# Masking the diagonal blocks after the exponential on GpSimd instead of before it on TensorE, in five attention turns

## What was changed

In turns 5 to 9 the "exp" groups no longer add the mask to the diagonal blocks by four matmuls each with `tri_k`. ScalarE exponentiates the unmasked scores, and GpSimd then overwrites with zero the elements of each diagonal block whose key lies after the query, in place in `pT`. A group takes one `affine_select`, or two where its diagonal blocks lie at two distances (the groups of key tiles 1 and 3): 28 in a turn, 24 over 256 elements per partition and 4 over 512. The pv products of these turns wait for the select in place of the exponential.

```diff
+SELECTED = range(A_TURNS + 5, A_TURNS + 10)
...
+        def diagonals(probs, parts):
+
+            cols = sorted(col for _, _, col in parts)
+            if cols[1] == 256:
+                return [probs.rearrange("p (x k) -> p x k", k=256)[:, :, 0:P]]
+            return [probs.rearrange("p (a c) -> p a c", a=2)[:, :, col:col + P] for col in cols if col < 512]
...
+                elif kind == "exp" and j in SELECTED:
+                    g, = at
+                    wait_read(pool, key)
+                    for diag in diagonals(pT[:, order.ring[key], :], FORMS[True].exp_groups[g]):
+                        last = nc.gpsimd.affine_select(out=diag, in_=diag, compare_op=ALU.is_ge, fill=0.0, base=0,
+                                                       pattern=[[0, diag.shape[1]], [1, P]], channel_multiplier=-1)
+                    last.then_inc(selected, 1)
...
-                    wait_read(pe, ("exp", j, form.pv_after(s, k)))
+                    if j in SELECTED:
+                        pe.wait_ge(selected, selects[j, form.pv_after(s, k)])
+                    else:
+                        wait_read(pe, ("exp", j, form.pv_after(s, k)))
...
-                    begun = set()
+                    begun, by_pool = set(), j in SELECTED
...
-                                         start=h % 2 not in begun, stop=False, skip_group_check=True)
+                                                start=h % 2 not in begun, stop=by_pool, skip_group_check=True)
...
-                    for half, bank in ((0, 0), (0, 1), (1, 0), (1, 1)):
+                    for half, bank in ((0, 0), (0, 1), (1, 0), (1, 1)) if not by_pool else ():
```

More of the change, by code:

```diff
@@ L645, in program @@
         pool_chain, rotated = sem("pool_chain"), sem("rotated")
+        selected = sem("selected")
         v_copied, split_done, stacked = sem("v_copied"), sem("split_done"), sem("stacked")
@@ L674, in wait_scattered @@
                 need(eng, scattered[k], 16 * ROUTE.before(x, k))
+        selects = {key[1:]: n + 1 for n, key in enumerate(key for key, _ in order.events
+                                                          if key[0] == "exp" and key[1] in SELECTED)}
+        def diagonals(probs, parts):
[3 more added lines that the diff above has]
+            return [probs.rearrange("p (a c) -> p a c", a=2)[:, :, col:col + P] for col in cols if col < 512]
         def tile_rows(n):
@@ L1100, in _ @@
                         pe.wait_ge(max_placed[g // form.exp_half], 32 * (j + 1))
-                    begun = set()
+                    begun, by_pool = set(), j in SELECTED
                     for h, k, col in form.exp_groups[g]:
                         n_q = len(form.askers(k)) * P
-                        nc.tensor.matmul(out[:, col:col + n_q], side(kT, j, h, SLOT, k * P, P),
-                                         side(qT, j, h, SLOT, k * P, n_q),
-                                         start=h % 2 not in begun, stop=False, skip_group_check=True)
+                        last = nc.tensor.matmul(out[:, col:col + n_q], side(kT, j, h, SLOT, k * P, P),
+                                                side(qT, j, h, SLOT, k * P, n_q),
+                                                start=h % 2 not in begun, stop=by_pool, skip_group_check=True)
                         begun.add(h % 2)
-                    for half, bank in ((0, 0), (0, 1), (1, 0), (1, 1)):
+                    for half, bank in ((0, 0), (0, 1), (1, 0), (1, 1)) if not by_pool else ():
                         some = slice(SLOT * bank, SLOT * bank + SLOT)
```

## The computation

```python
scores = jnp.einsum('bhqd,bhkd->bhqk', q_rot, k_rot) / jnp.float32(math.sqrt(dh))
scores = scores + decay_bias[None]
causal = jnp.tril(jnp.ones((n, n), dtype=bool))
scores = jnp.where(causal[None, None], scores, jnp.float32(-jnp.inf))
attn = jax.nn.softmax(scores, axis=-1)
out = jnp.einsum('bhqk,bhkd->bhqd', attn, v)
```

## Where the time went without the edit

| | |
|---|---|
| time, median of 3 runs | 1830.12 us (1829.41 to 1832.31) |
| the profiled execution: its time, its span | 1826.4 us, 1824.7 us |
| TensorE busy, share of the span | 1429.4 us, 78% |
| VectorE | 1032.4 us, 57% |
| GpSimd | 874.1 us, 48% |
| ScalarE | 722.2 us, 40% |
| mean granted TensorE clock, of full speed | 0.898 |
| exponentials (L981), whole span | 352, 1021 ns each |

### Profiler output for the unedited kernel

The page is one execution under the profiler, slowest core; times in us unless marked ns, Lnnn a source line. Parts: engine busy times, 40 slices in busy tenths (PEclk is TensorE's granted clock), DMA queues, the critical chain, the costliest instruction groups (busy, mean ns, idle before and its releaser), DMA issues.

```text
span 1824.7 us, 31960 instructions
## 1 busy us (share of the span) xinstructions
PE 1429.4 (78%) x12468; PEld 875.8 (48%) x12468; DVE 1032.4 (57%) x2063; ACT 722.2 (40%) x1013; POOL 874.1 (48%) x786
## 2 busy tenths in 40 slices
PE   4778597885638788988989888779979869996664
PEld 2446375654324444554544444445544435564553
DVE  4565635443387464646577776886646485523521
ACT  1232336222114343626355665445436243662111
POOL 3000346655443666656451122216676662765687
PEclk7779798898768899999999999999999989998787
DMA  4522244541431424424132122114243251443453
GB/s 98 161 71 60 76 100 105 129 120 40 101 72 49 105 62 94 105 37 109 30 68 60 54 60 59 31 36 121 49 102 95 44 102 19 96 94 77 91 114 61
DMA packets 165815, 143.87 MB, mean 79 GB/s; under 512 B 16865, under 2 KB 149154, under 8 KB 165666
## 3 DMA queue, kind: packets, MB, share of 16 engines
q1 hardware_dynamic: 120610, 108.24, 20.7%
q0 software_dynamic: 45056, 33.59, 12.9%
HBM read 73.28 MB, written 37.75 MB: 61 GB/s over the span
## 4 chain that ended last, share of the span: by engine, by line
PE 43%; DVE 20%; issue 15%; POOL 13%; ACT 4%; DMA 3%; SPq 2%; POOLq 0%; DVEq 0%; ACTq 0%
PE ps L1202 9%; PE ps L1056 6%; DVE s_mx L1460 6%; PE ps L1209 5%; PE ps L1170 4%; POOL s_xg L799 4%; POOL out L810 3%; PE ps L1086 3%; PE ps L1104 3%; PE ps L1177 2%; POOL x_from L810 2%; PE ps L1133 2%; ACT s_gel L973 2%; DVE s_pos L1380 2%; PE ps L1145 1%
## 5 line engine op out<-in xcount | busy, mean ns | idle before, releaser
L1460 DVE TENSOR_REDUCE s_mx<-ps 128x2 f32<-128x768 f32 (+3 forms) x384 | 428.8, 1129 | 172.8 <-PE ps L1094 168.1
L981 ACT ACTIVATE s_pT<-ps 128x1024 f32<-128x1024 f32 x352 | 346.5, 1021 | 116.2 <-PE ps L1113 111.1
L1202 PE MATMUL ps<-s_xgT,s_wexp 128*128 128x256 f32 (+1 forms) x768 | 274.8, 490 | 60.6 <-DVE s_eo L1499 24.6
L973 ACT ACTIVATE s_gel<-ps 128x512 f32<-128x512 f32 (+1 forms) x256 | 125.2, 490 | 453.3 <-PE ps L1202 336.9
L1484 DVE TENSOR_TENSOR s_hTe<-s_gel,ps 128x256 f32<-128x256 f32 (+1 forms) x192 | 97.4, 509 | 288.4 <-ACT s_gel L973 282.0
L810 POOL DMA_INDIRECT out<-s_eo,s_tokens x128 | 206.6, 1614 | 102.7 <-DVE s_eo L1499 66.5
L1086 PE MATMUL ps<-s_kT,s_qT 62*128 62x128 bf16 (+3 forms) x1280 | 153.8, 308 | 111.0 <-DVE s_mx L1460 40.3
L810 POOL DMA_INDIRECT x_from<-s_eo,s_tokens x96 | 156.1, 1626 | 142.0 <-DVE s_eo L1499 114.8
L1056 PE MATMUL ps<-s_pT,s_v 128*32 128x128 f32 (+3 forms) x2560 | 222.7, 437 | 0.2 <-ACT s_pT L981 0.2
L1202 PEld LDWEIGHTS ps<-s_xgT,s_wexp 128*128 128x128 f32 x768 | 143.9, 205 | 129.6 <-issue 57.9
L1104 PE MATMUL ps<-s_qT,s_kT 64*128 64x128 bf16 (+3 forms) x1280 | 143.5, 298 | 45.2 <-DVE s_mx L1460 29.7
(11 more groups left out here) (157 smaller groups left out, 2000.8 us busy)
## 6 DMA issues: line engine op xcount, KB each, us to landing
s_wexp<-w_exp SPq DMA_DIRECT2D x96, 384.0 KB
s_qT<-s_parts SPq DMA_DIRECT2D x120, 128.0 KB
s_kT<-s_parts SPq DMA_DIRECT2D x120, 128.0 KB
s_xm<-x SPq DMA_DIRECT2D x16, 256.0 KB, 3.2
xn_first<-s_m_xn SPq DMA_DIRECT2D x16, 256.0 KB
xn<-s_m_xn SPq DMA_DIRECT2D x16, 256.0 KB
out<-s_xm SPq DMA_DIRECT2D x16, 256.0 KB
x<-x SPq DMA_DIRECT2D x1, 3072.0 KB, 13.0
```

What stands on the lines that cost most here:

```text
L973: nc.scalar.activation(gel[:, nth % 2, 0:n_cols], slot(key)[:, 0:n_cols], ACT.Gelu)\
L981: last = nc.scalar.activation(pT[:, order.ring[key], :], here, ACT.Exp, scale=SCALE)
L1202: last = nc.tensor.matmul(out[:, N * part:N * part + n_cols], wexp[:, j % WEXP, part * FE + c * P:part * FE + (c + 1) * P], xgT[:, j % XGT ...
L1460: last = nc.vector.tensor_reduce(mx[:, t * H + h0:t * H + h0 + heads].rearrange("p (x a) -> p a x", a=2), here.rearrange("p (a x k) -> p a ...
```

## Timing with the edit

Run time went up by 1.1%.

The change makes the kernel slower: 1849.27 us in the median of 9 runs, against 1829.66 us of the kernel before in 10. The ratio is 1.0108 (95% interval 1.0087 to 1.0128), which is 20 us more, where 10 us less was forecast. The profiled execution after has a span of 1849.1 us.

A forecast was written before the change was run, and what follows sets the result against it. TensorE was taken to bound the five turns; 11 us won from the mask products, less 1 to 2 us for delays at GpSimd, gave 1820 us, between 1811 and 1829.

The forecast's parts named there:

- TensorE bounds the five turns: In the five turns TensorE is busy 226 of 263 us, so products taken from it there should shorten the turns.
- 60% of 19 us: Four mask products in each of 100 groups hold TensorE 19 us in five turns; 60%, 11 us, was let through.
- GpSimd has the room: 28 selects a turn on GpSimd, 18 us at 633 ns each, fit beside 9 us of other work in 53 us.
- The slack is tightest inside a burst of five exponentials: Between the third exponential's end and its pv: 0.78 us of slack against one select below 0.63 us.
- GpSimd's other waits: At the start of a turn, waits ordered before a select may hold up a few groups; within 1 to 2 us back.
- the allowance: The 1 to 2 us taken back from the gain for late selects and GpSimd's other waits.
- The strongest way to lose: Late selects make pv wait about 0.3 us in each of 100 groups, gain eaten: about 1842 us; slower: 0.12.

## Review

### Why the prediction was wrong

The main cause of the measured 20 us is the order of GpSimd's work. In each of the five turns the first product with the values (pv) waits for the select of the second exp group, and GpSimd, which takes its work in the order of its program, runs two 1 us powers for the row scales before that select. TensorE stands idle 2.2 us a turn, 11.0 us in all, just where its work is thin anyway, and it spends 65 us of the five turns at half clock, against 31 before. With these two powers moved behind the selects of the first two groups, and all else as in the change, the kernel took 1829.16 us against 1849.27, ratio to before 0.9989 (0.9967 to 1.0012); TensorE's wait fell to 0.9 us in all, and the granted clock of the five turns rose from 0.89 to 0.97. With only one power moved, the wait was 4.9 us and the time 1842.09, ratio 1.0085.

Point by point:

- *TensorE bounds the five turns, so taking products from it shortens them; 60% of 19 us gets through.* The sign was right, the size was not. With neither mask products nor selects the kernel gained 5.9 us (ratio 0.9968, 0.9942 to 0.9995), 31% of the 19. TensorE was busy 11.7 us less, and half of that came back as waiting. A busy share averages over a turn; in part of each of turns 5 to 8 VectorE runs without pause, and that part took 5.76 us with the mask products and without them.
- *GpSimd has the room: 18 us of selects a turn.* It has: the selects took 13 us a turn, and GpSimd was busy 119 of 286 us after the change. But room in the sum says nothing about when a result is there.
- *The slack is tightest inside a burst of five exponentials, 0.78 us, and suffices.* Right for that place: in the change the select there started at 985.88, took 0.41 us, and pv began at 986.35. It was the wrong place to look. The slack is smallest at the first pv of a turn, where GpSimd comes out of its rotation.
- *GpSimd's other waits, in order before a select, may hold up a few groups at the start of a turn; 1 to 2 us back for that and the rest.* This is the step that failed. The mechanism was named, but as a small sum for all five turns, where it is 2.2 us in each of them, before any effect of the clock. The trace of before had the number: GpSimd ran the two powers at 1008.81 and 1010.21, 1.01 us each, while the first pv began at 1010.18. Whoever puts a select behind the second power there, and a pv behind the select, moves that pv past 1011.2. The wait itself, 11.0 us for the five turns, is more than five times the allowance.
- *The strongest way to lose: selects end late, pv waits 0.3 us in each of 100 groups, 1842 us.* The right mechanism, spread wrongly: five waits of 2.2 us and not a hundred of 0.3. Its sum does not come out either: a hundred waits of 0.3 us are 30 us, and with the gain eaten, as it says, that is 1860 us; 1842 would need some 18 us of gain kept. A slower kernel was given a chance of 0.12.
- The clock did not occur in the prediction at all, and most of the loss runs through it. From the change to the same kernel with both powers moved, the five turns go from 286.1 to 268.1 us. Of these 18 us, 15.1 are busy time of TensorE: the same 2167 matmuls took 234.7 us in one and 219.6 in the other, at 65 and 17 us of half clock. Its idle time fell by only 2.9 us, for while the waits for selects shrank by 10.1, other waits took most of that back (those of the score products for VectorE's maxima grew by 6.3). The page "TensorE: Matmul & The Clock Gate" of the Trainium skill (section "What's actually happening") says that the clock follows "how busy the PE has been recently"; the trace agrees at the first pv: TensorE was busy 0.90 of the 2.80 us before the clock fell to 0.50 in turn 5. It is not the whole rule, for with both powers moved equally thin work there left the clock at 1.00. That the wait makes this half clock last longer fits (6.7 us with it, 3.3 in the kernel before), but no run shows it alone: with one of the two powers moved the waits were less than half as long and the half clock the same 65 us.

What is left with the order mended is no gain either: 0.9989, where the mask products' absence alone gives 0.9968. The five turns differ by 3.3 us (268.1 and 264.8). VectorE, slower beside the selects (below), is busy 4.8 us longer there (212.3 and 207.5); how much of the 3.3 us that makes was not tried alone.

What stays open: why, with the wait in place, the kernel without mask products spends so much longer at half clock in turns 7 to 9 than in 5 and 6 (about 20, 10 and 20 us against 7 each, the same in two profiles, ratio 1.0108), while the one with mask products and the same selects keeps to 7 us in each of turns 5 to 8 (1.0064). So the missing mask products share in the loss once the wait is there. Thinner work around the wait fits, but nothing was run that shows it alone. Some 9 us of the 24.4 between the two profiled spans also lie outside the five turns, in code that did not change. The part after them took 606.1 us before, 611.7 in the change and 612.0 in the kernel without mask products and selects, which was faster than before. That difference does not follow the times and is not explained here.

### What to carry to other kernels

When work moves to an engine with time to spare, look up in the trace what that engine is doing at the moment each result is needed, first of all at the start of a period, where its queue holds the next period's preparation; the place with the least slack is found there, not where the consumers are densest. If the new work feeds the critical engine, put it ahead of what is only needed later: here two 1 us operations, wanted by nobody for several microseconds, cost 20 us. And price an idle gap of TensorE at more than its length where its work is thin on both sides, because the clock may follow: between one power moved and both, 4.0 us less waiting came with 48 us less at half clock and turns shorter by 13.7 us.

### What the runs showed of the hardware

The granted clock differs from turn to turn, and does so reproducibly: two profiles of the change have the same five lengths within 0.04 us. Before, an ordinary turn (5 to 8) contains some half clock (0.94 to 0.97); with both powers moved, four turns in a row ran at 1.00, although TensorE had less to do. So less work does not by itself lower the clock. Nor does it take a wait for a select: the kernel without mask products and selects has no such wait and 0.97 in three ordinary turns, and in turn 5 of the change the clock fell 1.1 us before the wait began. Nor does thin work alone decide it. In the 8.80 us from the start of turn 5, TensorE did the same in the change, where the clock fell at the end of them, and with both powers moved, where it stayed at 1.00 (the change first; length, then PE, PEld, DVE, ACT, POOL, granted TensorE clock, DMA share, GB/s):

```profile
951.36:960.16 8.80, 6.17 (x41) 2.62 (x40) 7.02 (x18) 4.73 (x5) 7.46 (x6) 1.00 0.10 30
```

```profile
952.54:961.34 8.80, 6.18 (x41) 2.63 (x40) 7.02 (x18) 4.73 (x5) 7.46 (x6) 1.00 0.10 30
```

What decides the fall there is not shown. What the waits of 1 to 2 us go with is more time at half clock in all: 65 us with waits of 1.0 or 2.2 us a turn, 17 with 0.2, where the mask products are gone. And full work need not bring the clock back soon: late in turn 7 it stayed at 0.50 for 10.15 us with TensorE busy 10.01 of them.

VectorE is slower while GpSimd selects. With both powers moved, the normalisation of the mixture's rows and the last subtraction of the split took 416 and 1309 ns each; without selects 338 and 1225 ns (mean ns after the busy time):

```profile
L1341 DVE TENSOR_SCALAR s_m_xn<-s_xm,s_m_mv,s_m_rstd 128x128 f32<-128x128 f32 x20 | 7.1, 416 | 0.0
L1362 DVE TENSOR_TENSOR s_parts<-s_raw,s_parts 128x1024 bf16<-128x1024 f32 x5 | 6.5, 1309 | 0.2
```

```profile
L1345 DVE TENSOR_TENSOR s_parts<-s_raw,s_parts 128x1024 bf16<-128x1024 f32 x5 | 6.1, 1225 | 0.2
L1324 DVE TENSOR_SCALAR s_m_xn<-s_xm,s_m_mv,s_m_rstd 128x128 f32<-128x128 f32 x20 | 5.5, 338 | 0.0
```

The maxima, read from PSUM, kept their time (1222 ns before and after for 1024 columns). The "GPSIMD Engine Reference" of the Trainium skill (section "Key points") says that GpSimd shares its SBUF interfaces with VectorE and names VectorE instructions with two SBUF inputs among those it contends with; the subtraction, 7% slower, agrees. It is not always VectorE that pays: with both powers moved, two selects over 512 elements beside the first subtraction of the split, equally large, took 2.07 us, where one takes 0.64 elsewhere, and the subtraction kept its 1.23 us.
